# A graph network's last layer: fetching part of the edge rows by one-hot matmuls instead of by gathers

## The chip, the cores and the metric

The kernel runs on one core of a Trainium2 chip. The metric is the device time of one execution in microseconds, the median of three runs. A core has five engines with a queue each: TensorE (PE, matmuls; PEld is its weight load), VectorE (DVE), ScalarE (ACT), GpSimd (POOL) and SyncE (SP, which here only issues transfers). Engines wait for each other through semaphores.

## The reference

x has N = 3125 rows of 128 features; there are E = 100000 edges with a source, a target, one of 16 types and a weight. Four layers follow one another, each as x = x + layer(relu(layernorm(x))): two graph attention layers with 4 heads; three Krylov steps with the weighted adjacency matrix; three mean aggregations with layer norms; and last the layer that the change is about:

```python
et = edge_emb_W[edge_type]
m_in = jnp.concatenate([x[src], et], axis=-1)
m = jax.nn.relu(m_in @ msg_W.T + msg_b)
agg = jax.ops.segment_sum(m, dst, num_segments=x.shape[0])
deg = jax.ops.segment_sum(jnp.ones_like(dst, dtype=x.dtype), dst, num_segments=x.shape[0])
agg = agg / jnp.clip(deg, 1.0)[:, None]
out = agg @ upd_W.T + upd_b
h = x + out
```

The product with msg_W splits: relu(table[src] + typerow[type]), with table = x times the first 128 columns of msg_W (3125 rows), and typerow 16 rows with the bias in them.

## The kernel before

POOL first adds the edges into a dense matrix of weights and counts in HBM (line 635, 784 indirect transfers of 128 edges). While the attention layers run, it sorts the edges by target: line 656 writes 784 columns of 128 edge records to places in which each of the 25 tiles of 128 (or 125) target nodes has whole columns of its own. The sorted list has NCH = 808 columns.

The Krylov steps and the mean aggregations are six dense products, `aggregate(k)`, k from 0 to 5: 25 tiles of the matrix are streamed in by SP, and PE multiplies each (7 matmuls over 448 columns, line 692) into seven PSUM banks. An eighth bank, SM, holds small products, in turn.

The last layer runs in TURNS = 101 turns of 8 columns:
- POOL gathers for each column the 128 table rows of its sources from HBM into SBUF (line 666), two columns to a slot, eight slots. ACT copies the indices of a slot ahead of it (line 1309). A slot is free again when its messages are summed.
- SP broadcasts the types of the turn's edges (line 565, `load_types`), three turns ahead.
- DVE makes the one-hots of the target lanes (line 1789, 128x1024) and of the types (line 1792, 96x1024), and then twice adds the type rows that PE put in SM to four gathered columns (line 1799, 128x512).
- ACT applies the relu in place (line 1320).
- PE multiplies the type one-hots with the type rows (line 692, four per half turn), and scatters: messages times lane one-hots, 128x128 in f32, added at the offset of the column's target tile in the seven banks (line 1024). The offsets come by a load into PE's registers (line 1012).

No scheduler takes part: each engine's queue is the order in which the code is written, and the waits are written out.

Of the kernel before, what the change touches and what calls it, by code (L numbers as in the profile page):

```python
# [13 lines left out]
F32 = mybir.dt.float32  # L14
# [15 lines left out]
MARKS = 4  # L30
# [14 lines left out]
GB, GM, GS = 14, 2, 8  # L45
JUNK = GB * TP
NCH = 808
TURNS = NCH // (4 * GM)
HOT = 4 * GM
TW, TN = 112, 28  # L50
# [3 lines left out]
assert TW * TN == NP and NCH % (4 * GM) == 0 and NCH >= EC + NT - 1  # L54
assert TS * NT == N and 0 < XL <= TL <= TP and 0 < EL <= EC and EC % (2 * GB) == 0 and EC % (4 * GM) == 0 and NT == 1 + 3 * 7 + 3
# [127 lines left out]
def graph_layers(nc, x, src, dst, etype, eweight, W1, as1, ad1, b1, W2, as2, ad2, b2, LW,  # L183
# [3 lines left out]
    with ExitStack() as ctx:  # L187
# [20 lines left out]
        types_d = nc.dram_tensor("sorted_types", [NCH, TP], BF16).ap()  # L208
# [67 lines left out]
        def by_head(a):  # L276
# [27 lines left out]
        gs = sb("gather_index", [TP, GS, GM], I32)  # L304
# [14 lines left out]
        lane = edges[:, :, :].rearrange("p k c -> p (k c)")[:, 0:NCH].bitcast(F32)  # L319
        types = edges[:, :, :].rearrange("p k c -> p (k c)")[:, NCH:2 * NCH].bitcast(F32)  # L320
        msg_x = fm[0:TW, 5 * NP:5 * NP + TN * D].rearrange("p (t n) -> p t n", t=TN)

        hot = tiles[0:TP, 0:3 * HOT * TP].rearrange("p (s b n) -> p s b n", s=3, b=HOT)
        msg = tiles[0:TP, 2 * TN * D:2 * TN * D + GS * GM * D].rearrange("p (s b n) -> p s b n", s=GS, b=GM)
        type_rows = [tiles[0:TYPE_ROWS, 3072 + s * 512:3584 + s * 512].bitcast(BF16) for s in range(3)]
        type_hot = [tiles[0:TYPE_ROWS, 4608 + s * 512:5120 + s * 512].bitcast(BF16).rearrange("p (b n) -> p b n", b=HOT)
                    for s in range(3)]
        types_turned = tiles[0:TP, 6144:6592].bitcast(BF16).rearrange("p (b n) -> p b n", n=TP)
        assert 2 * TN * D + GS * GM * D <= 3 * NP and GS == 8 and TURNS % 2 and 3 * HOT * TP == 3072 and 6785 <= 2 * TN * D

# [56 lines left out]
        embT = wrec[0:32, 0:TYPE_ROWS]  # L387
# [6 lines left out]
        type_rest, type_id = tiles[0:TYPE_ROWS, 6592:6720], tiles[0:TYPE_ROWS, 6784:6785]  # L394
        type_stack = tiles[0:TYPE_ROWS, 6720:6784].bitcast(BF16)
# [19 lines left out]
        def _(sp):  # L415
# [129 lines left out]
            for j in range(3):  # L545
                stream(weight_m, k)
                k += 1
            sp.wait_ge(S("loops_removed"), 16)
            for j in range(3):
                if j == 1:  # L550
                    for s in range(2):
# [1300 lines left out]
```

## Time and profile before

| | |
|---|---|
| runs | 6012.97 us median, 6006.57 to 6075.56 |
| the profiled execution | 6043.88 us, its span 6042.2 us |
| busy in the span | PE 3146.0, DVE 3707.5, ACT 1793.5, POOL 3796.7 us |
| first message gather to last message scatter | 4831.0 to 6010.6 us |

The profiled execution is one of its own, so sums over its rows are made against its own span. In the page's 40 slices POOL is idle from about 3750 to 4800 us, which are the dense products, and then at six or seven tenths; PE is at nine and ten tenths in the dense products and at three or four in the last layer.

### The profile page before, as it was taken

What the parts mean: (1) busy time and instruction counts of PE and PEld (TensorE: products, weight loads), DVE (VectorE), ACT (ScalarE), POOL (GpSimd) and SP (SyncE); (2) the same over time, 40 slices, a digit from 0 to 9 for tenths busy, and PEclk for the clock granted to TensorE, in tenths of its full rate; (3) what the DMA queues carried; (4) which work ended last, traced back from release to release, by engine and by line L of the source; (5) the groups of instructions that cost most, each with busy time, mean ns of one, the idle gap of its engine ahead of it and who ended that gap; (6) DMA issues with size and microseconds to landing.
All of it is one profiled execution on the core that took longest, in us unless ns stands there. A gap on an engine that the chain in (4) does not pass through costs nothing.

```text
span 6042.2 us, 63329 instructions
## 1 busy us (share of the span) xinstructions
PE 3146.0 (52%) x18816; PEld 1822.8 (30%) x18817; DVE 3707.5 (61%) x4849; ACT 1793.5 (30%) x2589; POOL 3796.7 (63%) x2520
## 2 busy tenths in 40 slices
PE   1322222222246567762335777899999844444334
PEld 1322222222212222221332222444444433333333
DVE  5898889888769789973997999211211222222223
ACT  1000000000034379982445999200111211111112
POOL 0488888888888789987888996000000067776764
PEclk6555555555567689995557999899999955555556
DMA  9422222222279534333993343677566422222222
GB/s 410 146 1 1 1 1 1 1 1 1 1 261 348 174 108 121 89 94 127 312 311 90 102 108 97 213 278 275 202 233 232 161 63 63 63 63 62 63 61 53
DMA packets 468233, 753.53 MB, mean 125 GB/s; under 512 B 285071, under 2 KB 366014, under 8 KB 430506
## 3 DMA queue, kind: packets, MB, share of 16 engines
q1 hardware_dynamic: 298152, 694.94, 34.2%
q0 software_dynamic: 163840, 54.71, 9.3%
q10 hardware_dynamic: 6146, 2.68, 0.2%
q8 instruction: 51, 0.84, 0.1%
q14 instruction: 44, 0.36, 0.0%
HBM read 569.33 MB, written 163.52 MB: 121 GB/s over the span
## 4 chain that ended last, share of the span: by engine, by line
issue 22%; PE 20%; DVE 19%; POOL 16%; another core or an unknown queue 8%; DMA 6%; ACT 2%; SPq 1%; DVEq 1%; POOLq 1%; ACTq 0%
PE PS L692 18%; POOL edge_weight_and_count L635 15%; DVE tiles L1616 7%; DVE feature_major L1556 4%; DVE tiles L1609 4%; DMA tiles<-edge_weight_and_count 3%; POOL tiles L666 1%; DVE tiles L1799 1%; DVE tiles L1789 1%; DMA copies_then_records<-edge_count 1%; PE PS L816 1%; DMA tiles<-message_table,gather_index 1%; ACT copies_then_records L1159 1%; DVE tiles L1792 0%
## 5 line engine op out<-in xcount | busy, mean ns | idle before, releaser
L656 POOL DMA_INDIRECT sorted_edges<-record_slot,place_slot x784 | 1625.9, 2074 | 277.1 <-issue 235.7
L666 POOL DMA_INDIRECT tiles<-message_table,gather_index x808 | 811.3, 1004 | 1465.8 <-DMA message_table<-feature_major 1107.6
L635 POOL DMA_INDIRECT edge_weight_and_count<-weight_and_count,target x784 | 1234.7, 1575 | 447.7 <-issue 244.6
L692 PE MATMUL PS<-tiles 128*64 128x392 f32 (+2 forms) x4008 | 748.7, 471 | 959.1 <-DVE tiles L1616 278.5
L692 PE MATMUL PS<-tiles,node_major 128*128 128x448 f32 (+1 forms) x2100 | 812.8, 547 | 10.5 <-ACT node_major L1085 10.5
L736 PE MATMUL PS<-consts,key_slot 128*128 128x128 f32 x798 | 198.7, 426 | 1009.2 <-DVE target L1431 573.4
L1616 DVE SCALAR_TENSOR_TENSOR tiles<-tiles,copies_then_records 128x1568 f32<-128x1568 f32 (+1 forms) x400 | 701.7, 1796 | 25.4 <-ACT tiles L1190 17.7
L1556 DVE SCALAR_TENSOR_TENSOR feature_major<-tiles,s,feature_major 128x1600 f32<-128x1600 f32 (+3 forms) x384 | 679.6, 1852 | 48.8 <-ACT tiles L1146 38.0
L1799 DVE TENSOR_TENSOR tiles<-PS,tiles 128x512 f32<-128x512 f32 x202 | 139.7, 692 | 878.3 <-remote 563.0
L692 PEld LDWEIGHTS PS<-tiles 128*64 128x64 f32 (+2 forms) x4008 | 269.9, 136 | 1311.0 <-issue 404.5
L692 PEld LDWEIGHTS PS<-tiles,node_major 128*128 128x128 f32 (+1 forms) x2100 | 401.1, 193 | 399.8 <-issue 383.7
L736 PEld LDWEIGHTS PS<-consts,key_slot 128*128 128x128 f32 x798 | 154.1, 221 | 1033.0 <-DVE target L1431 586.6
L1408 DVE TENSOR_SCALAR_CACHE_REDUCE feature_major<-PS,key_slot 128x1792 bf16<-128x1792 f32 (+1 forms) x406 | 464.1, 1216 | 0.0
L1408 DVE TENSOR_SCALAR_CACHE_REDUCE tiles<-PS,key_slot 128x1792 bf16<-128x1792 f32 (+1 forms) x392 | 448.1, 1216 | 0.0
L1609 DVE SCALAR_TENSOR_TENSOR tiles<-feature_major,s 128x784 f32<-128x784 f32 (+1 forms) x400 | 397.1, 1040 | 21.6 <-DMA feature_major<-logit_row_parts 21.6
L1024 PE MATMUL PS<-tiles 128*128 128x128 f32 x1616 | 389.9, 418 | 15.8 <-ACT tiles L1320 6.3
L1190 ACT ACTIVATE tiles<-PS,s 128x784 f32<-128x784 f32 (+1 forms) x400 | 361.5, 905 | 70.4 <-PE PS L885 53.6
L1196 ACT ACTIVATE tiles<-tiles,s 128x784 f32<-128x784 f32 (+1 forms) x400 | 374.6, 937 | 0.0
L1183 ACT ACTIVATE PS<-feature_major,s 128x784 f32<-128x784 f32 (+1 forms) x400 | 362.8, 907 | 24.4 <-remote 12.3
L1024 PEld LDWEIGHTS PS<-tiles 128*128 128x128 f32 x1616 | 345.5, 315 | 35.6 <-issue 35.6
L692 PE MATMUL PS<-copies_then_records,consts 128*128 128x512 f32 (+3 forms) x350 | 211.6, 762 | 221.5 <-ACT copies_then_records L1152 133.3
L1320 ACT ACTIVATE tiles<-tiles 128x512 f32<-128x512 f32 x202 | 127.2, 630 | 595.3 <-DVE tiles L1799 519.1
(270 smaller groups left out, 3596.8 us busy)
## 6 DMA issues: line engine op xcount, KB each, us to landing
tiles<-edge_weight_turned SPq DMA_DIRECT2D x72, 1568.0 KB, 7.1
tiles<-edge_count SPq DMA_DIRECT2D x72, 1568.0 KB, 7.2
tiles<-edge_weight_and_count SPq DMA_DIRECT2D x48, 1600.0 KB
edge_weight_and_count<-feature_major SPq DMA_DIRECT2D x48, 1568.0 KB, 39.3
copies_then_records<-edge_count SPq DMA_DIRECT2D x192, 392.0 KB
tiles<-edge_weight_and_count SPq DMA_DIRECT2D x48, 1536.0 KB
edge_weight_turned<-copies_then_records SPq DMA_DIRECT2D x48, 768.0 KB
tiles<-sorted_types SPq DMA_DIRECT2D x101, 192.0 KB
```

The source lines that it names most:

```text
L635: nc.gpsimd.indirect_dma_start(out=edge_d, out_offset=bass.IndirectOffsetOnAxis(ap=idx[:, s, a:a + 1], axis=0), in_=pay[:, s, a, :], in_of ...
L656: nc.gpsimd.indirect_dma_start(out=rec_d, out_offset=bass.IndirectOffsetOnAxis(ap=place_slot[:, s, a:a + 1], axis=0), in_=rec_slot[:, s, a ...
L666: nc.gpsimd.indirect_dma_start(out=msg[:, s, a, :], out_offset=None, in_=table_d, in_offset=bass.IndirectOffsetOnAxis(ap=gs[:, s, a:a + 1] ...
L692: return nc.tensor.matmul(out_ap, lhsT, rhs, start=start, stop=stop)
L1024: last = nc.tensor.matmul(flat[:, bass.ds(at[s * GM + a], TP)], msg[:, block % 2 * 4 + s, a, :], hot[:, block % 3, s * GM + a, :], start=F ...
L1183: A_(kinks[h][0:n], two(rows[0:n, m % 2, 0, h, :]), ACT.Relu, bias=by_source(s8, t, h), scale=0.8).then_inc(S("kink_made"), 1)
L1190: A_(two(U[c % 3][0:n, h, :]), kinks[h][0:n], ACT.Exp, bias=by_source(s2, t, h)).then_inc(S("exp_e"), 1)
L1196: A_(U[c % 3][0:n, h, :], U[c % 3][0:n, h, :], ACT.Exp, bias=by_source(s2, t, h)).then_inc(S("exp_made"), 1)
L1408: v.tensor_scalar(e.columns(s, b, b, e.g).rearrange("p (a n) -> p a n", n=TP), turned_keys[s][:, b:e.g, :], ks[:, s, b:b + 1], None, ALU.i ...
L1556: v.scalar_tensor_tensor(part, mask[u][0:n, :], sc, part, ALU.subtract, ALU.min).then_inc(S("seg_step"), 1)
L1609: v.scalar_tensor_tensor(U[c % 3][0:n, h, :], rows[0:n, q % 2, 0, h, :], sc, rows[0:n, q % 2, 1, h, :], ALU.add, ALU.max).then_inc(S("u_ma ...
L1616: v.scalar_tensor_tensor(part, part, 1.0, B[c % 2][0:n, :].unsqueeze(1).to_broadcast([n, 2, AW]), ALU.min, ALU.mult).then_inc(S("w_made"), 1)
```

## The change

Of the 808 sorted columns the first NA = 576 are gathered as before, the last MC = 232 are not. Those are sorted a second time, by target tile and source tile: every pair of tiles has whole columns of its own, and the list is padded to NB = 864 columns. For such a column all sources lie in one tile of 128 nodes, so PE can fetch the rows: a one-hot of the source lanes times the node-major table tile in SBUF, added in SM to the type row. The last layer now runs in 144 rounds of 4 gathered and 6 fetched columns.

The second sort: DVE marks the columns by source tile, PE counts them at the end of aggregate 0 (25 bf16 matmuls of 232 columns) and ranks them in aggregate 1 (25 `rank_round`, two matmuls each, between the matmuls of seven tiles), DVE makes places of the ranks, POOL writes the 232 columns by indirect transfers, three or four after each of 72 tiles of aggregates 2 to 4, and loads the result ahead of aggregate 5, in which types and source lanes are split off, turned on PE (18 transposes) and written out. The sorted records are now loaded by POOL, not SP. ACT no longer copies indices. SP issues two broadcasts a round, 96 KB and 393 KB, three rounds ahead, in place of one of 192 KB a turn. The list in HBM for the second sort is cleared at the start. The core of the diff:

```diff
-TURNS = NCH // (4 * GM)
-HOT = 4 * GM
-TW, TN = 112, 28
+ROUNDS = 144
+GA, GB2, GH = 4, 6, 3
+NA, NB = GA * ROUNDS, GB2 * ROUNDS
+MC = NCH - NA
+RW2 = NB + MC
+PAIR = GA + GB2
+RING = 3
+GATHERED = 6
...
+            pool.wait_ge(S("places_made"), 2)
+            c = 0
+            for n in range(72):
+                pool.wait_ge(S("tile_free"), NT * (n // 24 + 2) + n % 24 + 4)
+                pool.nop(nofuse=True)
+                for _ in range(4 if n < MC - 3 * 72 else 3):
+                    nc.gpsimd.indirect_dma_start(
+                        out=part_d, out_offset=bass.IndirectOffsetOnAxis(ap=place2_i[:, c:c + 1], axis=0),
+                        in_=rec[:, NA + c, :], in_offset=None, bounds_check=TP * RW2 - 1).then_inc(S(f"records_sorted{c % 2}"), 16)
+                    c += 1
...
+            for i in range(ROUNDS):
+                if i >= GATHERED:
+                    pool.wait_ge(S("scattered"), i - GATHERED + 2)
+                    pool.nop(nofuse=True)
+                for a in range(GA):
                     nc.gpsimd.indirect_dma_start(
-                        out=msg[:, s, a, :], out_offset=None, in_=table_d,
-                        in_offset=bass.IndirectOffsetOnAxis(ap=gs[:, s, a:a + 1], axis=0)).then_inc(S(f"gathered{s}"), 16)
-            for s in range(GS):
-                pool.wait_ge(S("gather_index"), s + 1)
-                gather(s)
-            with pool.Fori(1, TURNS // 2) as i:
-                for s in range(GS):
-                    pool.wait_ge(S("gather_index"), i * GS + (s + 1))
-                    pool.wait_ge(S("messages_summed"), i * GS + (s + 1 - GS))
-                    pool.nop(nofuse=True)
-                    gather(s)
-            for s in range(4):
-                pool.wait_ge(S("gather_index"), TURNS // 2 * GS + (s + 1))
-                pool.wait_ge(S("messages_summed"), TURNS // 2 * GS + (s + 1 - GS))
-                gather(s)
+                        out=msg[i % GATHERED][:, a, :], out_offset=None, in_=table_d,
+                        in_offset=bass.IndirectOffsetOnAxis(ap=rec[:, i * GA + a, 0:1], axis=0)).then_inc(S(f"gathered{i % GATHERED}"), 16)
...
+            def rank_round(t, b):
+                i = 4 * RANK_TILES.index(t) + b // 2
+                if b % 2 or b // 2 > 3 or i >= NT:
+                    return
+                pe.wait_ge(S("spare_inputs_made"), 3)
+                pe.wait_ge(S("spare_results_read"), i + 2)
+                mm(SM[:, 0:MC], upto_b[:, :], marks[i], True, False)
+                mm(SM[:, 0:MC], picked[:, i, 0:1].to_broadcast([COPIES, TP]), base_parts, False, True).then_inc(S("spare_results_made"), 1)
...
+            def fill(u, half, at):
+                for c in range(GH):
+                    out_ap = SM[:, c * TP:(c + 1) * TP]
+                    type_term(out_ap, u, GA + half * GH + c, False)
+                    last = nc.tensor.matmul(out_ap, src_hot[u][:, half * GH + c, :], NMf[:, bass.ds(at[c], D)],
+                                            start=False, stop=True, skip_group_check=True)
+                last.then_inc(S("blocks_filled"), 1)
+            def message_round(i, u, g, first):
+                before, g_before = (u + RING - 1) % RING, (g + GATHERED - 1) % GATHERED
+                at = offsets(i, 0)
+                pe.wait_ge(S("hots_made"), i + 1)
+                if not first:
+                    pe.wait_ge(S("blocks_bent"), i * 3)
+                for c in range(GA):
+                    last = type_term(SM[:, c * TP:(c + 1) * TP], u, c, True)
+                last.then_inc(S("blocks_filled"), 1)
+                if not first:
+                    scatter(bent_ring[2 * before + 1], before, GA + GH, at[0:3])
+                pe.wait_ge(S("blocks_bent"), i * 3 + 1)
+                fill(u, 0, at[3:6])
+                more = offsets(i, 1)
+                if not first:
+                    pe.wait_ge(S("messages_made"), i * 1)
+                    scatter(msg[g_before], before, 0, (at[6], at[7], more[0], more[1]))
+                pe.wait_ge(S("blocks_bent"), i * 3 + 2)
+                fill(u, 1, more[2:5])
+                scatter(bent_ring[2 * u], u, GA, more[5:8]).then_inc(S("scattered"), 1)
...
+            def copy_type_sums(i):
+                act.wait_ge(S("blocks_filled"), 3 * i + 1)
+                A_(type_sums[i % RING], SM[:, 0:GA * TP], ACT.Copy).then_inc(S("blocks_bent"), 1)
+            def bend_block(i, half):
+                act.wait_ge(S("blocks_filled"), 3 * i + half + 2)
+                A_(bent_ring[(2 * i + half) % (2 * RING)].rearrange("p b n -> p (b n)"), SM[:, 0:GH * TP], ACT.Relu).then_inc(S("blocks_bent"), 1)
+            def bend_gathered(i):
+                act.wait_ge(S("types_added"), i + 1)
+                A_(msg[i % GATHERED], msg[i % GATHERED], ACT.Relu).then_inc(S("messages_made"), 1)
+            for i in range(ROUNDS):
+                copy_type_sums(i)
+                if i:
+                    bend_gathered(i - 1)
+                bend_block(i, 0)
+                bend_block(i, 1)
+            bend_gathered(ROUNDS - 1)
...
+            def place_pairs():
+                for i in range(NT):
+                    dve.wait_ge(S("spare_results_made"), i + 3)
+                    v.scalar_tensor_tensor(ranked, code, float(i + 1), SM[:, 0:MC], ALU.is_equal, ALU.mult).then_inc(S("spare_results_read"), 1)
+                    dve.wait_ge(S("spare_results_read"), i + 3)
+                    o(v.tensor_tensor(place2, place2, ranked, ALU.add))
...
-            for i in range(TURNS):
-                if i >= 3:
-                    dve.wait_ge(S("messages_summed"), 4 * (i - 2))
-                v.tensor_tensor(hot[:, i % 3, :, :], lane_row[:, :].unsqueeze(1).to_broadcast([TP, HOT, TP]),
-                                lane[:, group(i, HOT)].unsqueeze(2).to_broadcast([TP, HOT, TP]), ALU.is_equal).then_inc(S("lanes_made"), 1)
-                dve.wait_ge(S(f"types_in{i % 3}"), 16 * (i // 3 + 1))
-                v.tensor_scalar(type_hot[i % 3].rearrange("p b n -> p (b n)"), type_rows[i % 3], type_id, None,
-                                ALU.is_equal).then_inc(S("type_steps"), 1)
-                for half in range(2):
-                    dve.wait_ge(S("type_terms"), 2 * i + half + 3)
-                    slot = i % 2 * 4 + 2 * half
-                    for s in (slot, slot + 1):
-                        dve.wait_ge(S(f"gathered{s}"), (i // 2 + 1) * 16 * GM)
-                    v.tensor_tensor(msg[:, slot:slot + 2, :, :].rearrange("p s b n -> p (s b n)"), SM,
-                                    msg[:, slot:slot + 2, :, :].rearrange("p s b n -> p (s b n)"), ALU.add).then_inc(S("types_added"), 1)
+            def make_hots(i):
+                u = i % RING
+                if i >= RING:
+                    dve.wait_ge(S("scattered"), i - RING + 2)
+                v.tensor_tensor(hot[u], lane_row[:, :].unsqueeze(1).to_broadcast([TP, PAIR, TP]),
+                                lane[:, i, :].unsqueeze(2).to_broadcast([TP, PAIR, TP]), ALU.is_equal)
+                dve.wait_ge(S(f"types_in{u}"), 32 * (i // RING + 1))
+                v.tensor_scalar(type_hot[u][:, 0:GA, :].rearrange("p b n -> p (b n)"), type_rows[u], type_id, None, ALU.is_equal)
+                v.tensor_scalar(type_hot[u][:, GA:PAIR, :].rearrange("p b n -> p (b n)"), pair_rows[u][0:TYPE_ROWS, 0, :], type_id, None, ALU.is_equal)
+                v.tensor_scalar(src_hot[u].rearrange("p b n -> p (b n)"), pair_rows[u][:, 1, :], col("lane_id"), None,
+                                ALU.is_equal).then_inc(S("hots_made"), 1)
+            def add_types(i):
+                u = i % RING
+                dve.wait_ge(S("blocks_bent"), 3 * i + 1)
+                dve.wait_ge(S(f"gathered{i % GATHERED}"), 16 * GA * (i // GATHERED + 1))
+                rows_ = msg[i % GATHERED].rearrange("p b n -> p (b n)")
+                v.tensor_tensor(rows_, rows_, type_sums[u], ALU.add).then_inc(S("types_added"), 1)
+            make_hots(0)
+            make_hots(1)
+            for i in range(ROUNDS):
+                if i + 2 < ROUNDS:
+                    make_hots(i + 2)
+                add_types(i)
```

The orders show two places. DVE in the last layer before, one turn; the first row makes lane one-hots, `edges` holds the lanes:

```order
L1789 TENSOR_TENSOR tiles<-lane_row,edges 128x1024
L1792 TENSOR_SCALAR tiles<-tiles 96x1024 [waits types_in1]
L1799 TENSOR_TENSOR tiles<-PS,tiles 128x512 [waits gathered5,gathered4,type_terms]
L1799 TENSOR_TENSOR tiles<-PS,tiles 128x512 [waits gathered7,gathered6,type_terms]
L1789 TENSOR_TENSOR tiles<-lane_row,edges 128x1024
```

DVE in the last layer after, one round (L2048 lanes, L2051 and L2052 types of the gathered and of the fetched columns, L2053 source lanes, L2062 the add):

```order
L2048 TENSOR_TENSOR tiles<-lane_row,edges 128x1280 [waits scattered]
L2051 TENSOR_SCALAR tiles<-feature_major,attention_sum 96x512 [waits types_in0]
L2052 TENSOR_SCALAR tiles<-feature_major,attention_sum 96x768
L2053 TENSOR_SCALAR tiles<-feature_major,columns 128x768
L2062 TENSOR_TENSOR feature_major<-feature_major 128x512 [waits gathered1,blocks_bent]
L2048 TENSOR_TENSOR tiles<-lane_row,edges 128x1280 [waits scattered]
```

Where a turn had two adds whose first input was PSUM (`PS`), a round has one, and both of its inputs are in SBUF; the one-hots of a round wait for `scattered`, PE's signal at a round's end.

PE in the last layer before, half a turn (L692 type products, L1024 scatters, `tile_of_chunk` the offsets):

```order
L1012 TENSOR_LOAD tile_of_chunk
L692 MATMUL PS<-tiles 128x128 [waits types_added]
L692 MATMUL PS<-tiles 128x128 x3
L1024 ISA [waits messages_made]
L1024 MATMUL PS<-tiles 128x128
```

PE in the last layer after, one round (L1108 type products, L1129 fetches, L1113 scatters; `node_major` is the table, `feature_major` gathered messages or offsets):

```order
L1119 TENSOR_LOAD feature_major
L1108 MATMUL PS<-attention_sum,tiles 128x128 [waits blocks_bent,hots_made]
L1108 MATMUL PS<-attention_sum,tiles 128x128 x3
L1113 MATMUL PS<-tiles,feature_major 128x128
...
L1108 MATMUL PS<-attention_sum,tiles 128x128 [waits blocks_bent]
L1129 MATMUL PS<-node_major,tiles 128x128
...
L1113 ISA [waits messages_made]
L1113 MATMUL PS<-tiles,feature_major 128x128
...
L1108 MATMUL PS<-attention_sum,tiles 128x128 [waits blocks_bent]
L1129 MATMUL PS<-node_major,tiles 128x128
...
L1113 MATMUL PS<-tiles,feature_major 128x128
```

A round's scatters of gathered columns stand in its middle, behind `messages_made`, and belong to the round before; the last three scatters carry the signal on which DVE's next one-hots wait.

## Rows read from the trace of the kernel before

**Rows 1.** Windows: stretch, us, busy us per engine (x instructions), PEclk, DMA share, GB/s:

```profile
1800.00:2000.00 200.00, 121.76 (x201) 48.05 (x199) 200.00 (x115) 96.51 (x58) 163.93 (x113) 0.77 0.95 350
2700.00:2800.00 100.00, 26.97 (x114) 21.20 (x114) 7.39 (x13) 13.72 (x16) 74.63 (x83) 0.57 0.12 39
3300.00:3400.00 100.00, 73.29 (x372) 22.92 (x372) 98.93 (x76) 94.51 (x113) 91.63 (x29) 0.98 0.39 108
4480.00:4610.00 130.00, 130.00 (x358) 65.96 (x357) 4.37 (x7) 7.90 (x14) 0.00 (x0) 1.00 0.81 289
4831.00:6011.00 1180.00, 485.89 (x2447) 411.86 (x2445) 298.03 (x411) 188.25 (x598) 811.28 (x808) 0.55 0.24 61
```

**Rows 2.** Lines, 4831 to 6011: xcount, busy us, mean ns, idle before, releasers:

```profile
L666 POOL DMA_INDIRECT tiles<-message_table,gather_index x808 | 811.3, 1004 | 1465.8 <-DMA message_table<-feature_major 1107.6 <-issue 218.9 <-remote 92.6
...
L1799 DVE TENSOR_TENSOR tiles<-PS,tiles 128x512 f32<-128x512 f32 x202 | 139.7, 692 | 878.3 <-remote 563.0 <-DMA tiles<-message_table,gather_index 227.0 <-PE PS L692 47.9
L1320 ACT ACTIVATE tiles<-tiles 128x512 f32<-128x512 f32 x202 | 127.2, 630 | 595.3 <-DVE tiles L1799 519.1 <-issue 76.1
...
L1792 DVE TENSOR_SCALAR tiles<-tiles 96x1024 bf16<-96x1024 bf16 x101 | 48.6, 482 | 0.0
```

**Rows 3.** Timeline at full clock: start us, us, engine line; idle before, releaser:

```profile
5411.52 1.22 DVE L1789 TENSOR_TENSOR tiles<-lane_row,edges 128x1024 f32<-128x1024 f32 x1
...
5411.85 1.72 POOL L666 DMA_INDIRECT tiles<-message_table,gather_index  x1 [0.30 <-issue]
5412.66 0.47 DVE L1792 TENSOR_SCALAR tiles<-tiles 96x1024 bf16<-96x1024 bf16 x1
...
5413.19 0.40 PE L692 MATMUL PS<-tiles 96*128 96x128 bf16 x4 [0.70 <-DVE tiles L1792]
...
5413.42 1.11 PE L1024 MATMUL PS<-tiles 128*128 128x128 f32 x8
```

**Rows 4.** Timeline at half clock, with a late signal of TensorE:

```profile
5457.94 0.61 PE L692 MATMUL PS<-tiles 96*128 96x128 bf16 x4 [3.98 <-issue]
...
5458.35 2.02 PE L1024 MATMUL PS<-tiles 128*128 128x128 f32 x8
...
5469.60 0.69 DVE L1799 TENSOR_TENSOR tiles<-PS,tiles 128x512 f32<-128x512 f32 x1 [11.71 <-remote]
...
5473.17 0.95 POOL L666 DMA_INDIRECT tiles<-message_table,gather_index  x1 [3.52 <-PE PS L1024]
```

**Rows 5.** Groups by line and shape, DVE, 3800 to 4925:

```profile
L1720 DVE TENSOR_TENSOR feature_major<-PS,feature_major 128x448 f32<-128x448 f32 x21 | 13.1, 625 | 392.1 <-PE PS L692 389.9
...
L1644 DVE TENSOR_TENSOR feature_major<-feature_major 128x448 f32<-128x448 f32 x7 | 3.8, 620 | 4.8 <-ACT feature_major L1235 4.8
...
L1700 DVE TENSOR_SCALAR feature_major<-feature_major,columns 128x3136 f32<-128x3136 f32 x2 | 3.7, 1853 | 224.7 <-PE PS L772 224.7
L1681 DVE TENSOR_SCALAR feature_major<-feature_major,columns 128x448 f32<-128x448 f32 x7 | 3.0, 445 | 0.0
```

**Rows 6.** Timeline where the stretch begins:

```profile
4831.02 1.00 POOL L666 DMA_INDIRECT tiles<-message_table,gather_index  x1 [1107.60 <-DMA message_table<-feature_major]
...
4839.93 0.39 PE L692 MATMUL PS<-tiles 96*128 96x128 bf16 x4
...
4840.36 0.69 DVE L1799 TENSOR_TENSOR tiles<-PS,tiles 128x512 f32<-128x512 f32 x1 [3.96 <-PE PS L692]
```

**Rows 7.** Groups by line and shape, ACT, 3800 to 4925:

```profile
L1085 ACT ACTIVATE node_major<-PS 128x512 f32<-128x512 f32 x36 | 21.4, 595 | 607.4 <-PE PS L772 607.4
```

**Rows 8.** Line L656 in 1800 to 2000, 2700 to 2800, 3300 to 3700:

```profile
L656 POOL DMA_INDIRECT sorted_edges<-record_slot,place_slot x98 | 144.8, 1477 | 34.8 <-issue 29.0 <-POOL record_slot L653 5.8
...
L656 POOL DMA_INDIRECT sorted_edges<-record_slot,place_slot x73 | 73.5, 1007 | 24.9 <-issue 22.4 <-POOL record_slot L653 2.5
...
L656 POOL DMA_INDIRECT sorted_edges<-record_slot,place_slot x91 | 355.9, 3911 | 30.9 <-issue 25.9 <-POOL record_slot L653 5.0
```

**Rows 9.** Timeline where the last message scatter ends:

```profile
6008.55 2.07 PE L1024 MATMUL PS<-tiles 128*128 128x128 f32 x8 [4.27 <-ACT tiles L1320]
```

More of the change, by code:

```diff
@@ L29 @@
 TYPE_STEP = 256
-MARKS = 4
 TP = 128
@@ L325, in graph_layers @@
[L325 to L329, printed above, removed]
+        NMf = NM[:, :, :].rearrange("p t n -> p (t n)")
@@ L1027, in _, with type_term, scatter @@
-            with pe.Fori(0, TURNS // 6) as i:
-                for block in range(6):
-                    sum_block(i * 6 + block, block)
-            for block in range(TURNS % 6):
-                sum_block(TURNS // 6 * 6 + block, block)
+            pe.wait_ge(S("tiles_made"), 2)
+            def type_term(out_ap, u, c, stop):
+                return nc.tensor.matmul(out_ap, type_hot[u][:, c, :], type_stack[:, :], start=True, stop=stop, skip_group_check=True)
+            def scatter(messages, u, first, at):
+                for c, to in enumerate(at):
+                    last = nc.tensor.matmul(flat[:, bass.ds(to, TP)], messages[:, c, :], hot[u][:, first + c, :],
+                                            start=False, stop=False, skip_group_check=True)
+                return last
@@ new lines, in offsets @@
+            def offsets(i, half):
+                first = i * OFFSETS + half * 8
+                return nc.values_load_multi_w_load_instructions(
+                    offset_at[0:1, first:first + 8] if isinstance(i, int) else offset_at[0:1, bass.ds(first, 8)],
+                    engines=[mybir.EngineType.PE], min_val=0, max_val=(NT - 1) * TP,
+                    skip_runtime_bounds_check_because="a tile number of at most 24, times 128")[1]
+            def fill(u, half, at):
[5 more added lines that the diff above has]
+                last.then_inc(S("blocks_filled"), 1)
@@ new lines, in _ @@
+            for u in range(GATHERED):
+                message_round(u, u % RING, u, u == 0)
+            with pe.Fori(1, ROUNDS // GATHERED) as i:
+                for u in range(GATHERED):
+                    message_round(i * GATHERED + u, u % RING, u, False)
+            at, more = offsets(ROUNDS, 0), offsets(ROUNDS, 1)
+            pe.wait_ge(S("blocks_bent"), 3 * ROUNDS)
+            scatter(bent_ring[2 * RING - 1], RING - 1, GA + GH, at[0:3])
+            pe.wait_ge(S("messages_made"), ROUNDS)
@@ L1032, in _ @@
+            scatter(msg[GATHERED - 1], RING - 1, 0, (at[6], at[7], more[0], more[1])).then_inc(S("scattered"), 1)
             product([(adel, P0)], [("update_centred", 1)], "upd_out", ("agg_scaled", 0))
@@ L1711, in _ @@
             for j in range(3):
                 if j == 2:
[L1713 to L1717 removed]
+                    split_records()
                 for b in range(CH):
```

370 lines of the change are left out of this document (253 added, 117 removed).

## The prediction

> **What bounds the kernel now.** I read the windows first. The stretch from the first message gather to the last message scatter is 1180 us of the span's 6042.2; in it PE is busy 485.9 us, DVE 298.0, ACT 188.3 and POOL 811.3, at a mean granted clock of 0.55 [rows 1]. The groups of that stretch say who paces it: 808 gathers of L666 keep POOL busy 811.3 us (1004 ns each), and before them it stands still 218.9 us for "issue" and 92.6 us for "remote" [rows 2]. So one gather costs at least 0.95 + 0.30 = 1.26 us start to start, 808 of them 1018 us; the stretch took 1180 / 808 = 1.46 each. What is added to 1.26 has two sources. First, a gather that starts while L1789 (the lane one-hots, two SBUF inputs) runs is held: it took 1.72 us instead of 0.95 and ended 0.83 us after L1789 [rows 3]. Second, the adds of L1799 waited 563.0 us for "remote" [rows 2], which is a late signal of TensorE: the type products L692 were over at 5458.55, POOL went on gathering, and the add began only at 5469.60; POOL then waited 3.52 us for the scatters [rows 4]. Both slow the gathers a little; neither is the bound.
>
> Ahead of that stretch lie the aggregates, where PE is busy 130.0 of 130 us at clock 1.00 [rows 1]: any matmul put there adds its own time, while DVE has waited 389.9 us for PE in front of one line alone [rows 5] and POOL is idle.
>
> **What the change removes.** 808 gathers in 101 turns become 576 in 144 rounds of four. POOL's own work falls from 1018 to 576 x 1.26 = 726 us. The old stretch of 1180 us goes as a whole; what takes its place is 144 rounds, and the question is only how long a round is.
>
> **The new round.** Its waits form one ring: the end of PE's round i ("scattered") lets DVE make the one-hots of round i+2, then add the type sums of round i; ACT bends them; PE scatters them in the middle of round i+1, fills its second half, scatters three bent columns, and signals again. The order of both engines shows this. Piece by piece:
> - DVE. One-hots of lanes 128x1280 f32: L1789 takes 1.22 for 1024 columns [rows 3], so 1.22 x 1280/1024, less fixed cost, 1.49. Type one-hots of 512 and 768 columns bf16: L1792 takes 0.48 for 1024 [rows 2], I take 0.35 and 0.41. Source one-hots 128x768 into f32: not in the trace. From one SBUF input, 448 columns took 0.445 and 3136 took 1.854 [rows 5], which is 0.61 for 768; the slow bound is the two-input 448 columns at 0.620 [rows 5], 1.0 for 768. I take 0.61, as it is the same operation. The add 0.69 [rows 2]. Neighbours overlap by 0.08 (5411.52 + 1.22 against 5412.66 [rows 3]), four times: 1.49 + 0.35 + 0.41 + 0.61 + 0.69 - 0.32 = 3.2 us, at most 3.6.
> - ACT. The relu 0.63 [rows 2]; handoffs around it 0.04 and 0.13, and 0.05 into DVE, of the size of the 0.04 us from the end of the products to the add at 4840.36 [rows 6]. Together 0.85.
> - PE, second part of a round: 4 + 3 + 3 f32 columns, 20 passes, and 3 bf16 ones. Eight passes took 1.11 us at full clock [rows 3] and 2.02 us at half clock [rows 4]; 4 bf16 products 0.40 and 0.61 [rows 3, 4]. At full clock 2.4 + 0.25 = 2.65 (2.8 + 0.3 without any overlap between groups), at half clock 5.0.
> - The first part of PE's round (four type products, three scatters, three fills, 2.0 us at full clock) and ACT's copy of the type sums (0.60 for 512 columns out of PSUM [rows 7]) lie beside DVE's 3.2 us.
>
> The sum is 3.2 + 0.85 + 2.65 = 6.7 us at full clock. PE's work in it is 4.15 of 6.7 us, 0.62. Which clock goes with that? At PE busy 0.73 of a stretch the mean clock was 0.98, at 0.61 it was 0.77, at 0.41 it was 0.55 [rows 1]; mean 1.0 is the 2.4 GHz level, 0.5 the 1.2 GHz one. But a slow array makes itself busier: at half clock PE would work 7.9 of 9.1 us, 0.87, far above the 0.73 that already had full clock, so a round that begins slow does not stay slow. I take one round in ten at half clock: 6.7 + 0.24 = 6.9 us.
>
> **POOL beside it.** Four gathers are 5.04 us. The lane one-hots may now hold one gather by up to 1.49 + 0.83 - 0.95 = 1.4 us. The add used to have PSUM as one input and now has SBUF for both, so like L1789 it may hold a second by 0.69 + 0.83 - 0.95 = 0.6 us. That gives 5.0 to 7.0 us a round: with six rounds of buffers it stays just hidden behind 6.9. The Trainium skill, "SBUF — State Buffer", section "Who interferes with whom", states that a VectorE instruction with two SBUF inputs contends with a GpSimd instruction that reads SBUF, and that whoever comes second waits; the trace agrees for L1789, and by it the changed add blocks too, the upper end of 7.0.
>
> **The second sort.** Its 232 indirect writes sit in three aggregates, three or four per tile. Writes like them took 1.01 us each where DVE was busy 7.4 us in 100, 1.48 and 3.91 where it was busy throughout [rows 1, 8]; DVE is idle in the aggregates, so four take 4 x 1.31 = 5.2 us, beside a tile of 130/24 = 5.4 us: hidden. Its roughly 250 small operations of DVE lie in the waits of [rows 5]. What it puts on PE shows in full: 75 bf16 matmuls of 232 columns at about 0.1 us (4 of 128 columns take 0.40 [rows 3]) 7.5 us, 18 transposes 2.5 us, and waits of PE for DVE at the counts and of the second Lanczos vector for the placing, 3 to 15 us, I take 8. Together 18 us. The loads that move from SP to POOL, and the two broadcasts a round on SP (0.30 us of issue each, three rounds ahead), I cost at nothing; if the cover of three rounds went, a broadcast is late by what it takes beyond 20 us.
>
> **Sum,** against the profiled execution (span 6042.2, its time 6043.9, 30 us above the median of 6013.0): the first add now is at 4840.4 [rows 6], moved by 18 to 4858; 144 x 6.9 = 994; the last relu and scatter 2.6; the tail of 6042.2 - 6010.6 = 31.6 us as before [rows 9]. 4858 + 994 + 2.6 + 31.6 = 5886, that is 0.974 of 6042.2, and on the median 5858, say 5860 us. One tenth of a microsecond in a round is 14 us.
>
> **The rivals.**
> - *Gathers held at the port become the bound.* Both two-input operations hold a gather in each round and delays on both sides add: 7.2 to 7.6 us. For it: [rows 3] and the new second SBUF input. Against: not every gather meets one; buffers of six rounds even it out. 5900 to 5960. Chance 0.15.
> - *A mixed clock.* If half the rounds fall to the slow level, the mean is about 7.9 us, 6000. For it: 0.62 busy lies by the stretch with 0.77 [rows 1]. Chance 0.12. The Trainium skill, "TensorE: Matmul & The Clock Gate", "What's actually happening", says that the clock has two levels and follows how busy the array was of late; that alone does not choose between this case and mine.
> - *The signals of TensorE stay late.* 563.0 us in 202 adds is 2.8 us each. They hid behind POOL; now each one is on the ring. If a third of it stays, 7.7 us and 5970 (chance 0.08); if all stays, 9.5 us and 6230. Against: in the stretches in which POOL started an indirect transfer only every 2.0 us (98 in 200 us [rows 8]) or slower, no such wait stands in the trace; the new round asks for one per 6.9/4 = 1.7 us instead of 1.46.
> - *The other side: TensorE stays at 1.2 GHz.* A round is 3.2 + 0.85 + 5.0 = 9.1 us, the sum 6202, on the median 6170, 2.6% slower. It decides from 8.8 us a round. For it: mean clock 0.55 in today's stretch. Against: 0.87 busy. Chance 0.08.
> - *The second sort is not hidden.* At 3.91 + 0.30 us, four writes need 16.8 us a tile and the aggregates wait for them: hundreds of us, above 6250. DVE's idleness speaks against it. Chance 0.02.
>
> **How the numbers follow.** The forecast (6.4 to 7.15 us a round) has 0.50. A measurement can tell about 2% from no change here, which is 5893 us or 7.15 us a round; slower by 2% begins at 6133 us or 8.8 us. So faster 0.50; same 0.15 + 0.12 + 0.08 = 0.35; slower 0.08 + 0.02 + 0.05 (late signals in full) = 0.15. Range: from 6.4 us a round, 5780, to the mixed cases at 8.4 us, 6080; my own case alone is 5780 to 5893.
>
> **What would show it.** Rounds: the span between the lane one-hots of neighbouring rounds, 6.9 us, with the add directly behind them. If the add waits for gathers, the port rival holds; if it or ACT waits for "remote", the late signals do; if the last scatters take 2 us for 8 passes in a mean clock near 0.5, the slow clock does. Mean clock in the stretch: 0.9 or more. POOL: busy about 0.7 of it, waiting for scatters. The aggregates should end 18 us later, with the new writes at about 1.0 us. The forecast fails above all if a handoff in the ring costs more than the 0.05 to 0.13 us assumed, as nothing in the ring has slack.

## The result, and the profile after

The changed kernel takes 5911.4 to 6042.6 us in 26 runs, median 6005.7; the kernel before, in 26 runs beside them, has a median of 6027.7. The ratio is 0.991, with a 95% interval from 0.987 to 0.994: faster by 0.9%, which is no difference by the bound of 2%. That ratio compares fast runs alone, and fewer than half of the changed kernel's count as fast, so it may flatter: the medians of all runs stand at 0.996. The forecast was 5860 us, 0.974. So the sign was right, and at least two thirds of the gain are missing.

Single executions of either kernel differ by about 1%, and the traces show where: the first dense product starts at 3830.6 us in the trace of before and anywhere from 3752 to 3854 us in those of the changed kernel and its variants, though the attention layers ahead of it are the same code in all of the latter. I therefore compare the traces from the start of aggregate 0 on. From there to the end of the span the kernel before takes 2211.6 us and the changed one 2182.0, 29.6 less; a second trace of the changed kernel (e1 below) gives 2172.7, 38.9 less. In the median of the runs it is 22 us, by the ratio 56.

Windows of the changed kernel: aggregate 0's end, and the rounds. Columns as in [rows 1].

```profile
3980.00:4120.00 140.00, 117.18 (x349) 61.40 (x348) 91.52 (x287) 3.19 (x6) 0.00 (x0) 0.89 0.62 222
4930.00:5980.00 1050.00, 789.83 (x5792) 719.15 (x5791) 460.56 (x690) 288.60 (x551) 612.33 (x549) 0.90 0.39 99
```

Against [rows 1], PE in the last layer is busy 0.75 of the time instead of 0.41, POOL 0.58 instead of 0.69, and the mean clock is 0.90 instead of 0.55. The groups of the changed kernel, 4860 to 6000 us:

```profile
L741 POOL DMA_INDIRECT feature_major<-message_table,copies_then_records x576 | 642.8, 1116 | 664.3 <-PE PS L1113 300.2 <-DMA message_table<-node_major 220.9 <-issue 140.7
...
L2048 DVE TENSOR_TENSOR tiles<-lane_row,edges 128x1280 f32<-128x1280 f32 x144 | 214.8, 1492 | 623.6 <-PE PS L1113 600.5 <-remote 23.1
...
L2062 DVE TENSOR_TENSOR feature_major<-feature_major 128x512 f32<-128x512 f32 x143 | 104.0, 728 | 3.0 <-issue 3.0
L2053 DVE TENSOR_SCALAR tiles<-feature_major,columns 128x768 f32<-128x768 bf16 x144 | 98.9, 687 | 0.0
```

The waits answer to [rows 2]: POOL now waits 300.2 us for PE, and DVE's one-hots wait for PE's last scatters 600.5 us, while the add behind them waits 3.0 us in all. That is the ring of the prediction, and the gathers are not the bound. ("Remote" is the profile's word for a wait whose releaser it does not show; in [rows 4] it stands where TensorE had long finished.) One round of it at full clock, from one-hots to one-hots, in the timeline of the changed kernel:

```profile
5402.24 1.49 DVE L2048 TENSOR_TENSOR tiles<-lane_row,edges 128x1280 f32<-128x1280 f32 x1 [3.66 <-PE PS L1113]
...
5404.24 0.69 DVE L2053 TENSOR_SCALAR tiles<-feature_major,columns 128x768 f32<-128x768 bf16 x1
...
5404.85 0.74 DVE L2062 TENSOR_TENSOR feature_major<-feature_major 128x512 f32<-128x512 f32 x1
...
5405.62 0.63 ACT L1457 ACTIVATE feature_major<-feature_major 128x512 f32<-128x512 f32 x1 [2.48 <-DVE feature_major L2062]
...
5406.38 1.15 PE L1113 MATMUL PS<-tiles,feature_major 128*128 128x128 f32 x8 [1.94 <-ACT feature_major L1457]
...
5408.37 0.83 PE L1113 MATMUL PS<-tiles,feature_major 128*128 128x128 f32 x6
...
5409.24 1.49 DVE L2048 TENSOR_TENSOR tiles<-lane_row,edges 128x1280 f32<-128x1280 f32 x1 [3.66 <-PE PS L1113]
```

DVE 3.35 us (to 5405.59), ACT with its handoffs 0.79, PE 2.86: 7.00 us. But that is one kind of round. In the same timeline at 5020 us eight passes take 1.91 us, and the next one-hots come 8.63 us after the last:

```profile
5017.98 1.49 DVE L2048 TENSOR_TENSOR tiles<-lane_row,edges 128x1280 f32<-128x1280 f32 x1 [4.77 <-PE PS L1113]
...
5022.12 1.91 PE L1113 MATMUL PS<-tiles,feature_major 128*128 128x128 f32 x8 [1.71 <-ACT feature_major L1457]
...
5026.61 1.49 DVE L2048 TENSOR_TENSOR tiles<-lane_row,edges 128x1280 f32<-128x1280 f32 x1 [5.29 <-PE PS L1113]
```

Of 141 rounds (the first two one-hots are made ahead and not counted), 71 had full clock and took 7.02 us each; the other 70, in which it was at 1.2 GHz for a part, took 8.56, with one of 29.4 us among them. The mean is 7.78. Here and below a round counts as one at full clock if its mean clock is 0.97 or more.

### The profile page after: what moved, and what is told of

It reads as the page before. It is cut to its first block, busy times and chain, and to the rows that moved or that the text cites. A ratio compares the mean times of both kernels' runs of the same rounds, so it can differ in the third digit from the quotient of the medians.

```text
span 6036.0 us, 72052 instructions
## 1 busy us (share of the span) xinstructions
PE 3494.1 (58%) x22522; PEld 2166.7 (36%) x22523; DVE 3982.8 (66%) x5453; ACT 1905.4 (32%) x2559; POOL 3876.0 (64%) x2523
## 4 chain that ended last, share of the span: by engine, by line
PE 26%; DVE 22%; issue 19%; POOL 15%; DMA 5%; ACT 4%; another core or an unknown queue 3%; SPq 1%; DVEq 0%; POOLq 0%; ACTq 0%
PE PS L753 16%; POOL edge_weight_and_count L682 15%; DVE tiles L1745 7%; PE PS L1113 5%; DVE feature_major L1685 5%; DVE tiles L1738 4%; DMA tiles<-edge_weight_and_count 3%; PE PS L1129 3%; DVE feature_major L2062 2%; ACT feature_major L1457 1%; DVE tiles L2053 1%; DMA copies_then_records<-edge_count 1%; PE PS L930 1%; DVE tiles L2051 1%
## 5 line engine op out<-in xcount | busy, mean ns | idle before, releaser
L741 POOL DMA_INDIRECT feature_major<-message_table,copies_then_records x576 | 642.8, 1116 | 664.3 <-PE PS L1113 300.2
L753 PE MATMUL PS<-tiles 128*64 128x392 f32 (+1 forms) x3200 | 629.6, 515 | 282.9 <-DVE tiles L1745 280.0
L2048 DVE TENSOR_TENSOR tiles<-lane_row,edges 128x1280 f32<-128x1280 f32 x144 | 214.8, 1492 | 623.6 <-PE PS L1113 600.5
L1113 PE MATMUL PS<-tiles,feature_major 128*128 128x128 f32 x2880 | 471.8, 310 | 257.2 <-ACT feature_major L1457 257.0
L722 POOL DMA_INDIRECT paired_edges<-copies_then_records,edges x232 | 228.7, 986 | 599.1 <-issue 410.9
L1113 PEld LDWEIGHTS PS<-tiles,feature_major 128*128 128x128 f32 x2880 | 413.7, 218 | 283.9 <-issue 283.7
L753 PEld LDWEIGHTS PS<-tiles 128*64 128x64 f32 (+1 forms) x3200 | 199.1, 138 | 583.4 <-DVE tiles L1745 398.9
L1316 ACT ACTIVATE PS<-feature_major,s 128x784 f32<-128x784 f32 (+1 forms) x400 | 362.8, 907 | 24.3 <-DMA feature_major<-logit_row_parts 24.3
L1129 PE MATMUL PS<-node_major,tiles 128*128 x1728 | 366.9, 332 | 0.0
```

The source lines that it names most:

```text
L741: nc.gpsimd.indirect_dma_start(out=msg[i % GATHERED][:, a, :], out_offset=None, in_=table_d, in_offset=bass.IndirectOffsetOnAxis(ap=rec[:, ...
L753: return nc.tensor.matmul(out_ap, lhsT, rhs, start=start, stop=stop)
L1113: last = nc.tensor.matmul(flat[:, bass.ds(to, TP)], messages[:, c, :], hot[u][:, first + c, :], start=False, stop=False, skip_group_check= ...
L1129: last = nc.tensor.matmul(out_ap, src_hot[u][:, half * GH + c, :], NMf[:, bass.ds(at[c], D)], start=False, stop=True, skip_group_check=True)
L1316: A_(kinks[h][0:n], two(rows[0:n, m % 2, 0, h, :]), ACT.Relu, bias=by_source(s8, t, h), scale=0.8).then_inc(S("kink_made"), 1)
```

## The experiments

**e1, the control.** The changed kernel once more, in one series with e2 to e4.

> The changed kernel itself, as the measure for the other runs beside it. In its first profile a round takes 7.0 us where TensorE's clock is full for all of it (78 rounds) and 8.7 us where the clock is low in part (63 rounds), 7.8 us in the mean. Both theories below expect 0.985 to 0.995 of the kernel before, and again two kinds of rounds, 7.0 and 8.1 to 8.6 us.

Ratio 0.994 (0.990 to 0.998). 81 rounds at full clock took 7.04 us, 60 others 8.63, the mean 7.71.

**e2, the add ahead of the one-hots.**

```diff
             for i in range(ROUNDS):
+                add_types(i)
                 if i + 2 < ROUNDS:
                     make_hots(i + 2)
-                add_types(i)
```

> In VectorE's queue the add of round i now stands ahead of the one-hots of round i+2, nothing else changes. Theory A (the ring from the end of a round on TensorE through one-hots, add, relu and back sets the round): the add leaves the ring, and what remains is TensorE's own queue, about 0.24 + 0.89 + 1.2 + 1.15 + 1.2 + 0.83 = 5.5 us, and GpSimd's four gathers at 1.12 + 0.30 us = 5.7 us. Rounds of 5.7 to 6.3 us, TensorE's clock full throughout as it is hardly idle, some 220 us less in the whole: 0.95 to 0.96 of before. Theory B (the gathers set the round): the order of VectorE's queue is of no use, the round stays at 7.0 to 7.8 us, the whole at 0.985 to 0.995. Theory C: the gathers come near one in 1.5 us again, and the late signals of TensorE come back; rounds are short between stalls of 8 us, the mean 6.5 to 7.5 us, 0.965 to 0.985.

Ratio 0.965 (0.961 to 0.968). From aggregate 0 on 1997.3 us, 175 less than e1. The median round is 6.10 us, 128 rounds at full clock took 6.21, the mean is 6.44, and the mean clock in the rounds is 0.98. Theory A holds in its mechanism: two calls in another order take the add, the relu and the handoffs out of the ring. But the ratio and the mean lie between the ranges of A and C (A: 5.7 to 6.3 us, at most 0.96), and C has a share in it: late signals are back, 56.7 us of waits for remote on the relu of the fetched columns and 39.1 us on the one-hots, 20.6 of these once at the start. Windows of e2:

```profile
4930.00:5600.00 670.00, 550.33 (x4458) 493.11 (x4458) 354.16 (x531) 223.04 (x425) 476.75 (x424) 0.98 0.46 119
```

**e3, matmuls with zeros where PE idles,** and **e9, the same matmuls where it does not.**

```diff
                 more = offsets(i, 1)
+                for _ in range(4):
+                    nc.tensor.matmul(flat[:, 0:TP], zeros[:, 0:TP], zeros[:, 0:TP], start=False, stop=False, skip_group_check=True)
                 if not first:
                     pe.wait_ge(S("messages_made"), i * 1)
```

In e9 the two added lines stand behind `fill(u, 1, more[2:5])` instead.

> Four more f32 matmuls of 128x128 with zeros, added into the first bank, in each round ahead of the wait for the gathered messages, where TensorE stands idle for about 1.9 us at full clock; they change no value. Theory A (the longer rounds come from the clock alone, which falls as TensorE idles): the clock stays full, all rounds take 7.0 to 7.1 us, about 105 us less in the whole, 0.970 to 0.978 of before, though TensorE has more to do. Theory B (what lengthens the rounds is something else, and the low clock only follows from it): the 4 x 0.28 us of work change nothing or lengthen the rounds, 0.99 to 1.01.

> The same four matmuls with zeros as in e3_warm, but behind the second fill, where TensorE is busy and the end of the round waits for it. Theory A (the clock follows how much TensorE does, and a round at full clock is the ring): the clock stays full, and each round takes 7.0 + 1.0 = 8.0 us at an even pace, 30 us more than the changed kernel in the whole, 0.995 to 1.003 of before. Theory B (e3 was faster because the zeros filled just that gap ahead of the messages): the clock falls as before, rounds take 8.0 and 9.6 us, 140 us more than the changed kernel, 1.015 or above.

e3: ratio 0.981 (0.977 to 0.986). From aggregate 0 on 2099.1 us, 74 less than e1, with 576 matmuls more. 139 of 141 rounds took 7.02 us at full clock, so theory A of e3 held; of the 31 us short of its 105, 24 are one long round at the start, which stayed at 30.9 us. e9: ratio 1.023 (1.019 to 1.027), rounds of 7.9 and 9.5 us, 55 of them at full clock, mean 9.03. Here theory A of e9 fell and B held. Against e1 the mean round grew by 1.32 us; 0.86 is the added work, which here stands on the ring, and the rest is more slow rounds, 86 against 60. Windows of e3 and of e9:

```profile
4930.00:5600.00 670.00, 580.30 (x4762) 526.66 (x4761) 318.57 (x477) 200.05 (x382) 426.02 (x382) 1.00 0.42 107
```

```profile
4930.00:5600.00 670.00, 518.03 (x3779) 482.72 (x3778) 251.19 (x376) 157.83 (x302) 336.41 (x301) 0.88 0.33 85
```

Both issue the same matmuls in a round. In e9 PE is busy 0.77 of the time, more than in the changed kernel, and its clock is 0.88, no better. What differs is where PE stands still: the scatter of the gathered columns starts after 0.52 us of idleness in e3 and after 2.03 us in e9. The timelines of the two:

```profile
5302.91 1.13 PE L1149 MATMUL PS<-zeros 128*128 128x128 f32 x8
...
5304.56 1.15 PE L1113 MATMUL PS<-tiles,feature_major 128*128 128x128 f32 x8 [0.52 <-ACT feature_major L1459]
```

```profile
5416.88 1.15 PE L1113 MATMUL PS<-tiles,feature_major 128*128 128x128 f32 x8 [2.03 <-ACT feature_major L1459]
...
5419.27 1.91 PE L1154 MATMUL PS<-zeros 128*128 128x128 f32 x8
```

So the clock is a cause and not a consequence: filled, the pause costs nothing and the round returns to 7.02 us. And work elsewhere in the round, which leaves the pause of 2 us unbroken, does not mend the clock. One thing the two runs do not separate: e3 breaks the pause and also lifts the busy share to 0.87 (580.30 of 670 us), where e9 stays at 0.77, and e2, with the clock at 0.98, is at 0.82. No run has a share as high as that with the pause left whole. The pause alone does not settle it either, as the rounds at full clock of the changed kernel have it too (1.94 us in the timeline above).

**e4, the marks of the second sort earlier.**

```diff
+            column_tiles()
+            mark_sources()
             dve.wait_ge(S("group_turned"), NG)
             o(v.tensor_scalar(H, H, col("t2"), None, ALU.mult))
...
                 if j == 0:
-                    column_tiles()
-                    mark_sources()
+                    read_counts()
```

`read_counts` is the end of `mark_sources`, which waits for PE and copies the counts.

> VectorE prepares the marks of the second sort before it waits for the last transposes of aggregate 0, not behind that wait. Theory A: the 18.6 us for which TensorE stood before the counts of aggregate 0 vanish, and aggregate 0 takes about 140 us instead of 159.6; the whole is 19 to 25 us shorter, 0.004 in the ratio, near the edge of what can be measured. Theory B: another wait takes its place (the load of the records), and aggregate 0 stays at about 159 us.

In the changed kernel the counts waited for DVE:

```profile
3985.78 11.37 DVE L1814 SCALAR_TENSOR_TENSOR tiles<-tiles,bucket_starts 128x232 f32<-128x232 f32 x23
...
3998.57 4.83 DVE L1824 TENSOR_SCALAR feature_major<-edges 128x232 bf16<-128x232 f32 x25
...
4003.60 0.40 PE L753 MATMUL PS<-feature_major,smax 128*96 128x232 bf16 x1 [18.57 <-DVEq L1480]
```

With the edit aggregate 0 takes 138.6 us instead of the 160.2 of e1, as theory A expects, against 136.0 before the change, and the stretch from aggregate 0 on 2148.4 us, 24.3 less than e1. The ratio, 0.993 (0.989 to 0.996), can't resolve that; the traces do.

**e5, paced gathers.**

```diff
-                if i >= GATHERED:
-                    pool.wait_ge(S("scattered"), i - GATHERED + 2)
+                if i >= 2:
+                    pool.wait_ge(S("scattered"), i - 1)
                     pool.nop(nofuse=True)
```

> GpSimd starts the gathers of a round once the round two before it has ended on TensorE, so that at the start of the last layer 8 gathers follow one another without a pause instead of 24. All variants with 24 lose 25 to 31 us in one of the first rounds, with a wait for a late signal of TensorE. Theory A (late signals come from indirect transfers started back to back at one in 1.26 us for long): the long first round is gone, all else as in the changed kernel; about 20 us less, a ratio 0.003 to 0.004 below that of the changed kernel. Theory B (it is a matter of the loop's start, loading code or the like): the long round stays.

The long round at the start has halved: it is 14.1 us against 28.0 in e1, so 7 us over a usual round are left. Theory A is closer than B, but "gone" was too much. The stretch from aggregate 0 on takes 2138.3 us, 34 less than e1, of which more than a third is the clock (92 rounds at full clock instead of 81). The ratio is 0.994 (0.990 to 0.998). Waits at the start of the rounds in the changed kernel, and in e5:

```profile
DVE tiles L2048 <- remote: 23.1, 1, 23.1
ACT feature_major L1452 <- remote: 12.8, 2, 10.1
...
ACT feature_major L1447 <- remote: 10.0, 1, 10.0
```

```profile
ACT feature_major L1452 <- remote: 6.5, 2, 3.9
```

**e6, three gathers a round in e2's order.**

```diff
-                for a in range(GA):
+                for a in range(GA if i < GATHERED else GA - 1):
...
-                dve.wait_ge(S(f"gathered{i % GATHERED}"), 16 * GA * (i // GATHERED + 1))
+                dve.wait_ge(S(f"gathered{i % GATHERED}"), 16 * GA + 16 * (GA - 1) * (i // GATHERED))
```

> As e2_add_first, but from round 6 on only three of the four gathers of a round are issued; the fourth column keeps old rows, so the messages of 138 of the 808 columns are wrong, and the time is that of a kernel with fewer gathers. Theory A (rounds of 6.1 us in e2_add_first are set by GpSimd's four gathers, 4 x 1.42 us and the wait for a free slot): the round falls to 5.4 to 5.6 us, TensorE's own queue. Theory B (TensorE's queue with its waits for the one bank of small sums sets 6.1 us): the round stays at 6.0 to 6.1 us.

The median round is 5.37 us, 139 rounds at full clock took 5.26, in a single run. So PE's own queue allows 5.3 us, and with four gathers a round takes 6.1: the number is theory A's. Its reason is not borne out, as GpSimd's queue does not fill those 6.1 us: in e2 the gathers wait 95.3 us for PE, in 92 waits, and the add waits for a gather only once, 4.4 us. What differs is the handoff from PE's type products to ACT's copy of the type sums. The products and the copy in the changed kernel, and in e2 beside a gather:

```profile
5402.11 0.40 PE L1108 MATMUL PS<-attention_sum,tiles 96*128 96x128 bf16 x4
...
5402.55 0.60 ACT L1447 ACTIVATE feature_major<-PS 128x512 f32<-128x512 f32 x1 [0.49 <-PE PS L1108]
```

```profile
5339.82 0.40 PE L1108 MATMUL PS<-attention_sum,tiles 96*128 96x128 bf16 x4
...
5340.06 0.96 POOL L741 DMA_INDIRECT feature_major<-message_table,copies_then_records  x1 [0.31 <-issue]
...
5341.01 0.60 ACT L1447 ACTIVATE feature_major<-PS 128x512 f32<-128x512 f32 x1 [1.25 <-PE PS L1108]
```

The copy starts 0.04 us after the products in the one and 0.79 us in the other. Over all 144 rounds the median of this gap is 0.04 us in the changed kernel, 0.99 in e2 and 0.13 in e6, and the products end while a gather runs in 4 rounds of the changed kernel and in 95 of e2. So the round of 6.1 us goes with short late signals of TensorE, theory C of e2 in small, and this is a correlation: no run moves the gathers against the products by themselves.

**e7, e2, e4 and e5 together.**

> The three edits that stand for the three losses together: the add ahead of the one-hots (e2), the marks of the second sort ahead of the wait (e4) and the paced gathers (e5). If they are independent: rounds of 6.1 us without the long first one, aggregate 0 at 139 us, about 45 us less than e2_add_first, 0.955 to 0.960 of before. If the pacing takes from GpSimd the buffers it needs at 6.1 us a round, the round grows to 6.3 us or more and the ratio stays at 0.960 to 0.967.

Ratio 0.958 (0.953 to 0.964): the fastest version here. From aggregate 0 on 1966.3 us, 31 less than e2; aggregate 0 takes 138.5 us. It stayed short of the 45 us hoped for: the median round is 6.10 us and the long one at the start is gone, but the mean is 6.39, with late signals in 23 relus of the fetched columns (73.1 us). Nor are the three edits independent: with the paced gathers the add waits for gathers, 42.1 us in all against 4.4 in e2:

```profile
DVE feature_major L2066 <- DMA feature_major<-message_table,copies_then_records: 42.1, 41, 4.9
```

**e8 and e10, gathers further apart in the kernel before.**

```diff
                         in_offset=bass.IndirectOffsetOnAxis(ap=gs[:, s, a:a + 1], axis=0)).then_inc(S(f"gathered{s}"), 16)
+                    for _ in range(32):
+                        pool.nop(nofuse=True)
```

> The kernel before, with eight empty instructions on GpSimd behind each gather, so that gathers start about 1.6 to 1.8 us apart instead of 1.26. Theory A (late signals of TensorE come only where indirect transfers start at less than about 1.6 us apart for long): VectorE's waits for remote, 563 us before, nearly vanish, though the stretch grows to 808 x 1.7 = 1370 us, 180 us more in the whole. Theory B (they come from the loop's code on TensorE, its register loads or branches): they stay at about 2.8 us for each of the 202 adds.

> As e8_before_spaced, in which eight empty instructions left the gathers at 1.26 us start to start, so that it tested nothing; now 32 stand behind each gather. If that brings the gathers to 1.6 us or more apart: theory A (late signals of TensorE come with indirect transfers started at less than about 1.6 us apart for long) expects VectorE's waits for remote to fall from 563 us to below 100 us, and the stretch to grow by no more than the spacing asks, to about 808 x 1.7 = 1370 us; theory B (they come from the loop's code on TensorE) expects them to stay at 2 to 3 us for each add. If the spacing stays at 1.26 us, it tests nothing again.

The diff is that of e10; e8 has 8 in the place of 32. Neither moved the gathers: with 8 empty instructions and with 32 they still start 1.26 us apart in the median, 1.46 and 1.45 in the mean. The ratios are 0.999 (0.996 to 1.002) and 0.998 (0.996 to 1.000), the waits for remote 721.3 and 561.1 us. They tested nothing.

## Why the prediction was wrong

- **What bounded the kernel before, and what the change removes.** The 1180 us stretch went as a whole, as forecast. That the gathers alone set its length was not tested: e8 and e10, which were to space them, did not.
- **The ring.** Right in its members; e2, which takes the add out of it, shows it. Its size at full clock was forecast as 6.7 us and is 7.0: DVE 3.35 instead of 3.2 (the source one-hots 0.69, not 0.61, the add 0.73), ACT 0.79 instead of 0.85, PE 2.86 instead of 2.65. This is 0.3 x 144 = 43 us.
- **The clock. This is the step that failed:** "I take one round in ten at half clock". It was half of the rounds, in part of each; they took 8.56 us. I read the clock from the busy share of long stretches in [rows 1] and argued that a slow round makes itself busier, so that it does not last. Slow rounds are busier and none of the stretches stays slow; but in the next rounds the clock falls again. Nearly every round, also at full clock, has PE standing still for 1.9 us in one piece, and with that piece filled (e3) the clock stays full. The share itself was taken too low: 2.65 and 2.0 us of PE's work are 4.65 and not 4.15 of 6.7 us, and measured it is 5.10 of 7.02, or 0.73 in the rounds at full clock. By [rows 1] that share went with 0.98, so the reading of the clock from a share failed even with the right one. The term was 0.2 us a round; measured, it and the long round at the start are 7.78 - 7.02 = 0.76, 109 us in all, of which that round has 22. The rival of a mixed clock, 7.9 us and a chance of 0.12, is what came true in its mechanism; that its 6000 us met the median so closely is partly luck, as its two kinds of rounds were 6.7 and 9.1 us and not 7.02 and 8.56. e3 shows that the clock is the cause. Why it falls in one round and not in its neighbour stays open.
- **Late signals.** Rightly taken as a rival that mostly does not come: between rounds they are gone. At the start, when POOL had 24 free buffers and started gathers 1.26 us apart, one round took 22 us more than the others, of which pacing the gathers removes 14 (e5); I had no term for that.
- **POOL.** Right that it hides: mean 1.116 us a gather, 0.58 busy. Of the two holds only one came. 140 gathers started beside L2048, and the typical one took 1.61 us and ended 0.83 after it. 133 started beside the add, whose inputs are now both in SBUF, 0.01 to 0.02 us after it, and all took 0.95 to 0.96, so the price of 0.6 us for the add was nothing here. It is not nothing always: the add does hold gathers in other runs, 7 in e2 and 29 in e7, which took up to 1.50 us and ended 0.83 us after it, as beside the one-hots. One of them in e7:

```profile
5335.68 0.67 DVE L2066 TENSOR_TENSOR feature_major<-feature_major 128x512 f32<-128x512 f32 x1
5335.69 1.49 POOL L741 DMA_INDIRECT feature_major<-message_table,copies_then_records  x1 [0.31 <-issue]
```

  The sentence of the Trainium skill, "SBUF — State Buffer", "Who interferes with whom", that two SBUF inputs contend with a GpSimd instruction that reads SBUF, fits the one-hots and, by e2 and e7, the add as well. What spared the 133 is not shown.
- **The second sort.** The writes are hidden, 987 ns each, as forecast. The 18 us on PE are 31.8: from aggregate 0's start to the first zeroing of banks for the messages, 1035.1 us against 1003.3. The count cost 23.6 us in aggregate 0 alone, as its DVE work sits behind a wait for the transposes of the same aggregate and not in the idle time of [rows 5]. I costed that wait within "3 to 15 us" by the total of DVE's idleness, without asking at which instruction the new work begins.
- **The sum.** 43 + (109 - 0.2 x 144 = 80) + 14 = 137 us above the forecast; the trace from aggregate 0 on says 29.6 saved where 156 were forecast in the same terms, 126 missing. Of the 11 too many, 9 are the first two rounds, whose one-hots stand 2.6 us apart where the sum counts a full round. The range, 5780 to 6080, held the median of 6005.7.

## What to carry to other kernels

When work moves onto TensorE in a ring with other engines, list where TensorE stands still in one round and for how long in one piece; the busy share of a long stretch alone doesn't tell the clock that it will get (0.73 went with 0.98 in [rows 1], 0.75 with 0.90 and 0.77 with 0.88 here). Look in the other engines' queues for work in the ring that doesn't need to be there: here the order of two calls was worth more than the whole change. And for work put into idle time, find the instruction it stands behind, not the total of the idle time.

## What the runs showed of the hardware

- Four matmuls with zeros in a pause, 1.13 us of 7, gave back 74 us; the same four outside it cost 0.029 in the ratio.
- Signals of TensorE came late in the stretches in which GpSimd starts indirect transfers densely. With one gather per 1.46 us in the mean (before) all engines together waited 655.6 us for remote, DVE 563.0 of them; at 1.6 (e2, e7) about 100 to 120; in the changed kernel and e1 (1.9) 49, all of it in the first rounds, where 24 gathers follow one another at 1.26; at 1.85 and paced there (e5) 6.5. Single waits reached 26 us (e9). Shorter ones, of about 1 us, stand at ACT's copy of the type sums in e2. Why a signal is late then, the traces do not show; e8 and e10, meant to test it in the kernel before, did not space the gathers, so beyond e5 it is a correlation.
- An elementwise operation of VectorE with both inputs in SBUF held gathers on GpSimd, which then ended 0.83 us after it: 140 beside the one-hots of the changed kernel, 29 beside the add in e7; 133 that started within 0.02 us of the add in the changed kernel were not held.
- Empty instructions behind a gather on GpSimd took no time that shows, even 32 of them.
